# A two-layer spectral convolution: the second layer's start, its inputs and weights, and the ends of the inverse transform

### What does this kernel compute?

```python
def reference(x, w1, w2, w_re, w_im, idx0, idx1):
    # layer 0: kx in 0..31 and -32..-1, ky in 0..31, a matrix for each mode
    f = rfftn(gn(x), axes=(1, 2), norm='ortho')
    o = zeros_like(f)
    o[:, :32, :32] = einsum('bxyi,ioxy->bxyo', f[:, :32, :32], w1)
    o[:, -32:, :32] = einsum('bxyi,ioxy->bxyo', f[:, -32:, :32], w2)
    x = x + irfftn(o, s=(256, 256), axes=(1, 2), norm='ortho')
    # layer 1: the modes of a disc of radius 16, given by idx0 and idx1
    f = rfft2(gn(x), axes=(-3, -2))
    y = einsum('bfi,fio->bfo', f[:, idx0, idx1], w_re + 1j * w_im)
    o = zeros_like(f)
    o[:, idx0, idx1] = y
    return x + irfft2(o, axes=(-3, -2))
```

### What was edited?

The code of the mixing and that of the second layer become one block with no barrier between. The second layer's weights are packed to half the columns in four buffers, of which two are loaded during the mixing's first groups and two near its end; the modes of ky = 0 are settled for groups 0 to 4, 5, 6 and 7 apart, in VectorE's queue between the groups of the mixing (`zero_modes`). The second layer's inputs are kept in the upper half of the partitions as well (`keep_upper`), so that `inputs` works on 128 partitions in two operations in place of 64 in four. In the inverse transform, the first copies are shared between ScalarE and VectorE, the first two stores go in four and two parts, the last store in four, the last load in two, and the wait for the stores is moved to the block behind. The factor of two on the sum of products goes into the constant `gpq`. In the diff, code that only moves within the file is left out.

```diff
+        x2 = right_mem[:, 4096:8192].rearrange("p (s b r y) -> p s b r y", s=SLOTS, b=B, r=2)
+        y_half, x0_two, y0_new, prod0 = [right_mem[:, 512 * k:512 * k + 512] for k in range(4)]
...
+        WL = 2048
+        wl = [work_mem[:, at:at + WL].rearrange("p (h y r k o) -> p h y r k o", h=2, y=8, r=2, k=2)
+              for at in (4096, 6144, 0, 2048)]
+        xl = [work_mem[:, 8192 + 768 * k:8960 + 768 * k].rearrange("p (h y l b) -> p h y l b", h=2, y=8, l=3)
               for k in range(2)]
...
+                    hk = 2 * half
+                    pool.wait_ge(y_saved[hk], g + 2)
+                    nc.gpsimd.tensor_tensor(
+                        x2[0:64, 2 * g + half, :, :, :],
+                        tb[hk][0:64].rearrange("p b (r y) -> p b r y", r=2)[:, :, :, 0:8],
+                        spec[0:64, :, 2 * g + half, 0:32].rearrange("p b (r y) -> p b r y", r=2)[:, :, :, 0:8], ALU.add)
+                    nc.gpsimd.tensor_copy(t0[:, 2 * g + half, :, :], tb[hk][:, :, 0:32:16]).then_inc(t_used[hk], 1)
...
+                for hk in range(4):
+                    pool.wait_ge(wo_ready[hk], 2 * NGX)
+                nc.gpsimd.memset(work_mem[:, 0:2 * WL], 0.0).then_inc(wl_clear, 1)
...
+                for t in range(2):
+                    pool.dma_start(ring[t], x_p[0, 0, t]).then_inc(xd_in[t], 16)
+                pool.wait_ge(xs_ready, 1)
+                pool.dma_start(ring[2], x_p[B // 2, 0, 0]).then_inc(xd_in[2], 16)
...
             def _(sp):
-                with sp.Fori(1, NGX) as g:
+                def load_w(g):
                     for half in range(2):
                         for kh in range(2):
                             sp.wait_ge(wo_ready[2 * half + kh], 2 * g)
                         load_weights(sp, half, [(q, g + 8 * q if half == 0 else g * -1 + (32 - 8 * q)) for q in range(NQ)])
+                def load_v(n):
+                    for blk, half, m0, cnt in disc_runs(NGX - 1 - n, start):
+                        sp.dma_start(wl[n % 4][C * blk:C * blk + C, half, 0:cnt, :, blk % 2, :].rearrange("p y r o -> p (y r) o"),
+                                     v[m0:m0 + cnt].rearrange("m r i o -> i (m r) o")).then_inc(wl_in[n % 4], 16)
+                sp.wait_ge(wl_clear, 1)
+                load_v(0)
+                load_w(1)
+                load_v(1)
+                load_w(2)
+                for n, kx, ky in ((0, 0, R_DISC), (1, R_DISC, 0), (2, -R_DISC, 0)):
+                    sp.dma_start(ws[C * n:C * n + C, :, n, :],
+                                 v[start[kx] + ky].rearrange("r i o -> i r o")).then_inc(ws_in, 16)
+                with sp.Fori(3, NGX) as g:
+                    load_w(g)
+                sp.wait_ge(wl_clear, 2)
+                load_v(2)
+                load_v(3)
+                for n in range(4, NGX):
+                    sp.wait_ge(yl_ready[n % 2], n // 2 - 1)
+                    load_v(n)
...
-                                        wl[k][rows, half, y, r, 2 * yh:2 * yh + 2, :].rearrange("p k o -> p (k o)"),
+                                        wl[n % 4][rows, half, y, r, :, :].rearrange("p k o -> p (k o)"),
...
+                def keep_upper(g, half):
...
+                    nc.vector.tensor_tensor(
+                        x2[64:128, 2 * g + half, :, :, :], y_b[:, :, :, 8:16],
+                        tb[hk][0:64].rearrange("p b (r y) -> p b r y", r=2)[:, :, :, 8:16], ALU.add)
...
+                def zero_modes(lo, hi):
+                    slots, late = slice(2 * lo, 2 * hi), hi == NGX
+                    old, two, new, prd = [modes(m)[:, slots] for m in (y_half, x0_two, y0_new, prod0)]
...
+                    linked(dve, nc.vector.tensor_scalar(old, y_of, 0.5, None, ALU.mult))
...
+                    halves = [m.rearrange("p (g h b r) -> p h g b r", g=NGX, h=2, b=B)[:, :, lo:hi]
+                              for m in (y_half, y0_new)]
+                    pair = [P, 2, hi - lo, B]
+                    linked(dve, nc.vector.tensor_tensor(
+                        halves[1][:, :, :, :, 0], halves[0][:, 0, None, :, :, 0].to_broadcast(pair),
+                        halves[0][:, 1, None, :, :, 0].to_broadcast(pair), ALU.add))
...
+                    if not late:
+                        linked(dve, nc.vector.tensor_copy(y_of, new))
...
+                    linked(dve, nc.vector.tensor_tensor(prd, two, new, ALU.add))
...
+                    linked(dve, nc.vector.scalar_tensor_tensor(out=prd, in0=prd, scalar=0.5, in1=new,
+                                                               op0=ALU.mult, op1=ALU.mult))
+                    if late:
+                        linked(dve, nc.vector.tensor_reduce(qs_last[:, 4, :], prd.rearrange("p s b r -> p b s r"),
+                                                            AX.XY, ALU.add))
+                    else:
+                        to_second_layer(slots)
...
+                normalise(0, 0)
+                linked(dve, nc.vector.memset(rest, 0.0))
+                nc.vector.memset(work_mem[:, 2 * WL:4 * WL], 0.0).then_inc(wl_clear, 1)
+                normalise(0, 1)
+                account(0, 0)
...
+                normalise(1, 0)
+                account(0, 1)
+                with dve.Fori(1, NGX - 3) as g:
+                    body(g)
+                body(NGX - 3)
+                zero_modes(0, NGX - 3)
+                body(NGX - 2)
+                zero_modes(NGX - 3, NGX - 2)
+                normalise(NGX - 1, 1)
+                account(NGX - 1, 0)
+                zero_modes(NGX - 2, NGX - 1)
...
+                for kh in range(2):
+                    sums_of(NGX - 1, 1, kh)
+                    if kh == 0:
+                        keep_upper(NGX - 1, 1)
+                    products_of(NGX - 1, 1, kh)
+                    add_products(NGX - 1, 1, kh, qs_last[:, 2 + kh, :])
+                    if kh == 0:
+                        zero_modes(NGX - 1, NGX)
...
+                linked(dve, nc.vector.tensor_tensor(dc_new, dc[0:C], ps[0:C, 0:B], ALU.subtract))
+                linked(dve, nc.vector.tensor_tensor(qs_last[0:C, 5, :], dc_two, dc_new, ALU.add))
+                linked(dve, nc.vector.scalar_tensor_tensor(out=qs_last[0:C, 5, :], in0=qs_last[0:C, 5, :], scalar=0.5,
+                                                           in1=dc_new, op0=ALU.mult, op1=ALU.mult))
+                nc.vector.tensor_reduce(q_all, qs_last.rearrange("p n b -> p b n"), AX.X, ALU.add).then_inc(q_ready, 1)
...
+                last_two = slice(SLOTS - 2, SLOTS)
+                to_second_layer(last_two)
+                linked(dve, nc.vector.scalar_tensor_tensor(out=x2[0:C, 0, :, 0, 0], in0=dc_new, scalar=2.0, in1=dc_two,
+                                                           op0=ALU.mult, op1=ALU.add))
...
-                    for yh in range(2):
-                        for half in range(2):
-                            src = x2[0:64, 2 * g + half, :, :, 8 * yh:8 * yh + 8].rearrange("p b r y -> p r y b")
-                            dst = xl[k][64 * yh:64 * yh + 64, half, :, 1:3, :].rearrange("p y r b -> p r y b")
-                            last = nc.vector.tensor_tensor(dst, src, rs1[0:64, None, None, :].to_broadcast([64, 2, 8, B]),
-                                                           ALU.mult)
+                    for half in range(2):
+                        last = nc.vector.tensor_tensor(
+                            xl[k][:, half, :, 1:3, :].rearrange("p y r b -> p r y b"),
+                            x2[:, 2 * g + half].rearrange("p b r y -> p r y b"),
+                            rs1[:, None, None, :].to_broadcast([P, 2, 8, B]), ALU.mult)
                     last.then_inc(xl_pos[k], 1)
...
+                for j in (2, 3):
+                    save_transposed(dve, nc.vector.tensor_copy, 0, j, 0, (1,))
...
+        FIRST_PARTS, LAST_PARTS = (4, 2), (1, 4)
...
+                def store(p, n, t, parts=1):
+                    s, step = 2 * (n % 2) + t, 4 // parts
+                    for e in range(0, 4, step):
+                        last = e + step - 1
+                        sp.wait_ge(y_taken[last % 2], 16 * p + 4 * n + 2 * t + last // 2 + 1)
+                        cols = slice(1024 * e, 1024 * (last + 1))
+                        sp.dma_start(out_p[p + (B // 2) * (n % 2), n // 2, t][:, cols],
+                                     ring[s][:, cols]).then_inc(out_stored[s], 16)
+                for n in range(4):
+                    for t in range(2):
+                        store(0, n, t, FIRST_PARTS[t] if n == 0 else 1)
...
                 for n in range(4):
-                    sp.wait_ge(out_stored[n], 16 * B)
+                    for t in range(2):
+                        store(B // 2 - 1, n, t, LAST_PARTS[t] if n == 3 else 1)
...
                 for e in range(8):
-                    save_u(0, e)
+                    save_u(0, e, (0,))
...
+                def save_first(e):
+                    dve.wait_ge(u_banked[1], e + 1)
```

(177 more changed lines are left out.)

307 lines of the change are left out of this document (104 added, 203 removed).

### Where does the old version spend its time?

The page is one execution under the profiler, slowest core; times in us unless marked ns, Lnnn a source line. Parts: engine busy times, 40 slices in busy tenths (PEclk is TensorE's granted clock), DMA queues, the critical chain, the costliest instruction groups (busy, mean ns, idle before and its releaser), DMA issues. The chain is left out here.

```text
span 1300.5 us, 31882 instructions
## 1 busy us (share of the span) xinstructions
PE 1214.5 (93%) x13232; PEld 753.9 (58%) x13232; DVE 789.9 (61%) x1020; ACT 505.0 (39%) x783; POOL 530.1 (41%) x492
## 2 busy tenths in 40 slices
PE   4999999999999699956799999999999999999994
PEld 2565666566656599956655555555555555555541
DVE  5787877778686678877534444545445454454543
ACT  1444444444444689940234233142332414324210
POOL 6877777777776389961201021110201111011000
PEclk9999999999999899987899999999999999999998
DMA  9988888888888177726638999999999999999997
GB/s 361 348 330 340 345 306 342 334 315 340 329 347 227 34 131 129 142 40 174 173 137 343 424 419 426 426 426 426 426 424 423 423 426 428 427 420 423 426 426 315
DMA packets 147981, 425.99 MB, mean 328 GB/s; under 512 B 98304, under 2 KB 98432, under 8 KB 131504
## 3 DMA queue, kind: packets, MB, share of 16 engines
q1 hardware_dynamic: 138272, 288.71, 60.4%
q0 software_dynamic: 9616, 135.88, 25.3%
HBM read 290.35 MB, written 134.22 MB: 326 GB/s over the span
## 5 line engine op out<-in xcount | busy, mean ns | idle before, releaser
L1240 PE MATMUL ps<-work_mem,ct 128*128 128x512 f32 x1024 | 479.2, 607 | 6.2 <-DVE right_mem L1296 3.6
L684 DVE BATCH_NORM_STATS2 right_mem<-work_mem 128x512 f32 (+1 forms) x512 | 306.9, 679 | 103.6 <-DMA work_mem<-x 103.1
L1240 PEld LDWEIGHTS ps<-work_mem,ct 128*128 128x128 f32 x1024 | 182.5, 190 | 197.3 <-issue 144.1
L1296 DVE TENSOR_TENSOR right_mem<-ps,right_mem 128x1024 f32<-128x1024 f32 x128 | 156.4, 1224 | 224.0 <-PE ps L1240 173.2
L1267 ACT COPY work_mem<-ps 128x512 f32<-128x512 f32 x256 | 137.1, 589 | 355.0 <-PE ps L1225 355.0
L516 PE MATMUL ps<-work_mem,ct 128*32 128x512 f32 x1024 | 248.5, 606 | 0.0
L1296 DVE TENSOR_TENSOR left_mem<-ps,left_mem 128x1024 f32<-128x1024 f32 x128 | 156.6, 1224 | 110.6 <-PE ps L1240 106.8
L1225 PEld LDWEIGHTS ps<-ct,work_mem 64*128 64x128 f32 x2048 | 126.6, 191 | 96.8 <-issue 96.8
L474 POOL TENSOR_TENSOR right_mem<-work_mem 128x1024 f32<-128x1024 f32 x64 | 153.1, 2392 | 65.6 <-PE ps L524 47.0
L474 POOL TENSOR_TENSOR ct<-work_mem 128x1024 f32<-128x1024 f32 x64 | 153.4, 2397 | 38.8 <-PE ps L524 38.8
L1225 PE MATMUL ps<-ct,work_mem 64*128 64x128 f32 x2048 | 150.1, 288 | 5.2 <-PEq L945 4.7
(11 more groups left out here) (125 smaller groups left out, 1176.0 us busy)
## 6 DMA issues: line engine op xcount, KB each, us to landing
work_mem<-x SPq DMA_DIRECT2D x128, 1024.0 KB, 8.9
left_mem<-x POOLq DMA_DIRECT2D x32, 2048.0 KB, 14.4
right_mem<-x POOLq DMA_DIRECT2D x32, 2048.0 KB, 15.0
out<-left_mem SPq DMA_DIRECT2D x32, 2048.0 KB, 15.0
out<-right_mem SPq DMA_DIRECT2D x32, 2048.0 KB, 12.8
work_mem<-w SPq DMA_DIRECT2D x64, 256.0 KB, 4.5
work_mem<-v SPq DMA_DIRECT2D x40, 64.0 KB, 2.3
spec_mem<-idx POOLq DMA_DIRECT2D x2, 207.5 KB, 5.1
```

The costliest lines, as they stand in the source:

```text
L684: last = nc.vector.bn_stats(bn[:, 4 * i + 2 * k + wh, 6 * g:6 * g + 6], xr[:, 2 * wh:2 * wh + 2, :, CG * g:CG * g + CG])
L1240: last = nc.tensor.matmul(bank(2 * (e % 2) + d), bh[:, P * t:P * t + P], uu[:, 1024 * j + 512 * d:1024 * j + 512 * d + 512], start=True, s ...
L1296: nc.vector.tensor_tensor(piece, bank(2 * (e % 2), 2), piece, ALU.add).then_inc(y_taken[e % 2], 1)
```

### How long did it take before?

| | |
|---|---|
| time, median of 3 runs | 1300.1 us (1299.18 to 1306.97) |
| profiled execution: its own time | 1302.27 us |
| profiled execution: its span | 1300.5 us |
| TensorE busy | 1214.5 us (93%) |
| VectorE busy | 789.9 us (61%) |
| ScalarE busy | 505.0 us (39%) |
| GpSimd busy | 530.1 us (41%) |
| bytes moved by DMA, mean rate | 425.99 MB, 328 GB/s |

### Did it help?

Change in run time: +1.7%.

The changed kernel takes 1323.33 us (median of 4 runs, 1321.9 to 1325.49), the kernel before 1300.14 us. The ratio is 1.0168, with a 95% interval of 1.0131 to 1.0206: slower by 1.7%, where 25 us less had been forecast. The span of the profiled execution is 1320.4 us, 19.9 us more than before.

The account below looks back on a forecast made before the run. TensorE was taken to bound the mixing, TensorE and the transfers of x the inverse, with TensorE waiting between. Savings of 34 us less 9 lost gave 25 us saved: 1275 us, range 1264 to 1289.

Parts of the forecast that it names:

- VectorE's load in a half of the mixing: Mixing: VectorE waits only 1.85 us on TensorE in a half, so the added ky = 0 work doesn't fit.
- a strided copy of 4.0 us between the layers: Gap of 22.9 us between mixing and second layer: counted there with the barrier and a chain of small operations.
- The ky = 0 pieces: Mixing: TensorE waits about 6 us for normalised modes and 1 or 2 for the next group.
- The weights queued early: Mixing: TensorE waits 1 or 2 us for weights queued behind the second layer's.
- The gains: Join of the layers and inverse: 11, 10, 6 and about 7 us saved, 34 in all.
- The stretch between the layers: Mixing's last product to second layer's first: 22.9 us falls to an estimated 12, so 11 saved.
- the second layer: First product to last outputs: 48.3 us falls to 38 with inputs at 1.1 us per group, 10 saved.
- the way from its last outputs to the first product over kx: Start of the inverse: half the sixteen first copies go to VectorE, last transposed copies are shared, 6 us saved.
- the rest of the inverse: Later inverse: parts in the 11.6 us of storing behind the last addition and at the first store save about 7.
- The strongest way to the other side: Mixing: ky = 0 pieces and early weight loads stall every group about 4 us, 30 in all: 1306 us; slower, chance 0.04.

### Why was the prediction wrong?

The prediction said 1275 us: 34 us gained at the join of the two layers and in the inverse, 9 lost in the mixing. Measured were 1323.3 us against 1300.1.

**The step that failed: VectorE's load in a half of the mixing** (each of its eight groups has two halves). The forecast took the durations of VectorE's operations in the old trace as fixed, found 1.85 us of slack on VectorE in a half, and asked only what the new ky = 0 work would do to that slack. But the durations depended on GpSimd. The change cut GpSimd's bookkeeping in each half from one full addition and two copies to a quarter of the addition and one copy. Its next operations, a negation and an ordering of weights that both read SBUF (the on-chip memory that these engines work from; PSUM is the one that takes TensorE's results), thereby came to start beside VectorE's two normalise operations, which read both inputs from SBUF. VectorE had to wait: the pair took 6.04 us in place of 2.44, a half about 10 us in place of 7.6, and the mixing 168.4 us in place of 124.2. The forecast named no term for GpSimd at all.

A sign of it stood in the old trace. The forecast counted a strided copy of 4.0 us between the layers as the copy's own time. GpSimd ran a fill of 3.51 us beside it, and the copy ended 0.35 us after the fill; the copy of the same size back to the strided places took 0.62 us. That suggests that most of the 4.0 us was waiting; it was not tried apart.

**The main cause of the measured outcome is this collision.** Shown in three ways. With GpSimd's negation made to wait for the normalise operations, the changed kernel took 1297.1 us and not 1323.3, though only a wait had been added. With the small second input of the normalise operations put into PSUM, and GpSimd left as it was, it took 1298.2 us and the pair 2.09 us, beside the same GpSimd operations. And with GpSimd's shorter bookkeeping alone put into the old kernel, that went from 1302.1 to 1326.7 us. The Trainium skill, "SBUF — State Buffer", section "Who interferes with whom", says that a VectorE instruction with two inputs in SBUF contends with a GpSimd instruction that reads SBUF, and that one with at most one such input, outside the two-port modes, does not; the pair at 6.04 us with two and at 2.09 us with one agrees. Whether the operation with one SBUF input that took 4.53 us (below) ran in such a mode, no run here shows.

**The ky = 0 pieces**, the small VectorE operations that the change put between the groups of the mixing, were priced at 7 to 8 us of waiting, as the main loss. Cutting them to one group took off 8 to 9 us, but in the traces the mixing gained only 5.2 us of it and the stretch behind the mixing 5.3, so that this total is near the price is in part luck. Where GpSimd was made to wait, TensorE's two waits behind the pieces came to 5.34 and 2.09 us, near the price as well, though the added wait has a share in them. The mechanism was in part another: the first operation of the largest piece, which reads one input from SBUF, took 4.53 us because GpSimd was in its way too, and 0.50 us where GpSimd waited. The weights queued early were priced at 1 or 2 us; early in the mixing TensorE waited 3.10 us for an ordering of weights that had itself waited 4.3 us for their transfer.

**The gains were mostly there, 24.3 us where 34 had been named.** The stretch between the layers fell from 22.9 to 14.2 us (12 forecast; just ahead of it, the first operation of group 6's ky = 0 piece took 3.42 us beside a fill by GpSimd that the change had put there), the second layer from 48.3 to 40.5 (38 forecast), the way from its last outputs to the first product over kx from 18.9 to 15.0, so 3.8 saved and not 6, and the rest of the inverse from 640.2 to 636.3, so 3.9 saved and not 7. The inverse is full of products and transfers in both kernels (621 us of TensorE in 636 to 640), and 2.8 of the 3.9 us are the shorter tail behind the last addition (8.8 us in place of 11.6). What the parts at the first store are worth was not tried alone.

**The strongest way to the other side** was stated as stalls of 4 us in every group, 30 in all, from the ky = 0 pieces and early weight loads: 1306 us. Losses in every half did come from the third group on, and the mixing lost 44 us in all, but mainly from a cause that the forecast hadn't seen.

With the collision removed by the wait, the change is worth 0.4%, and not the 1.9% forecast. The mixing still takes 136.1 us against 124.2: 7.4 are the two waits of TensorE behind the ky = 0 pieces, 2.4 are pauses of 0.4 to 0.5 us between groups, and about 2 are products that ran slower behind the longer wait (512 of them in 17.0 us and not 15.1). The wait's own cost at the start, about 4.6 us, lies ahead of the mixing and comes on top.

### What carries over to other kernels?

A VectorE operation's time in a trace holds only for what GpSimd did beside it. Before work is taken off GpSimd, ask which of its operations will then start earlier, and whether VectorE is at that moment in an operation that can be held up: here one with two SBUF inputs, or a one-input copy or scaling from SBUF to SBUF. A wait that puts GpSimd behind kept its negation apart from both kinds; a small broadcast operand in PSUM helped the first kind only. An engine with time to spare can still be the one that keeps two others in step.

### What did the runs show of the hardware?

Once GpSimd was ahead, VectorE did not get in between its operations: one normalise operation lasted 5.07 us and ended 0.85 us after the last of four GpSimd operations in a row. The last of those four, and the VectorE operation:

```profile
530.78 5.07 DVE L1028 TENSOR_TENSOR work_mem<-spec_mem,small 128x512 f32<-128x512 f32 x1
...
532.53 2.47 POOL L780 TENSOR_TENSOR left_mem<-work_mem,ct 128x1024 f32<-128x1024 f32 x1
```

In the kernel before, VectorE did get in after one GpSimd operation, and the small copy behind it waited; a VectorE copy also got in between two GpSimd fills in a row (3.51 us, and 3.86 for the second). Which of the two gets the next turn is not settled by these runs, and wasn't tried apart.

VectorE's one-input copies and scalings from SBUF to SBUF were held up too, even by a GpSimd fill, which reads nothing; operations with two inputs beside such a fill were not. The first two rows are from the kernel before, the others from the changed kernel with GpSimd's negation made to wait:

```profile
574.38 3.51 POOL L951 MEMSET work_mem<- 128x4096 f32 x1
583.21 0.62 DVE L1086 COPY spec_mem<-work_mem 128x512 f32<-128x512 f32 x1
...
581.69 3.50 POOL L825 MEMSET work_mem<- 128x4096 f32 x1
581.91 0.39 DVE L1108 TENSOR_TENSOR right_mem<-right_mem 128x16 f32<-128x16 f32 x2
582.34 2.93 DVE L1117 COPY spec_mem<-right_mem 128x64 f32<-128x64 f32 x1
```

The copy of 2.93 us ended 0.08 us after the fill, where the same copy for another group took 0.23 (573.50); the two-input operations just before it took 0.39 us for two beside the fill, as they did without one (573.08). In the kernel before, the strided copy between the layers ran from 574.21 beside two GpSimd fills (a short one from 574.18 and the one shown) and took 4.03 us, against 0.62 for the copy back (line 1086).

VectorE seems to claim its turn before it starts. The start of the mixing in the changed kernel, timelines of GpSimd (its negation) and of VectorE (a fill of its own, and the normalise operations queued behind it):

```profile
447.25 4.27 POOL L788 TENSOR_TENSOR work_mem<-spec_mem,small 128x256 f32<-128x256 f32 x1
...
446.48 3.47 DVE L1151 MEMSET work_mem<- 128x4096 f32 x1 [0.92 <-DVE work_mem L1150]
...
449.87 2.49 DVE L1028 TENSOR_TENSOR work_mem<-spec_mem,small 128x512 f32<-128x512 f32 x2
```

And the same with the second input of the normalise operations in PSUM:

```profile
449.68 0.89 POOL L788 TENSOR_TENSOR work_mem<-spec_mem,small 128x256 f32<-128x256 f32 x1
...
449.26 3.47 DVE L1154 MEMSET work_mem<- 128x4096 f32 x1 [0.92 <-DVE work_mem L1153]
```

A negation by GpSimd took 4.27 us, from VectorE's fill into the normalise operations, and 0.89 us beside the same fill where those read PSUM. So VectorE's fill itself wasn't in the way; that an operation still in the queue already claims the way is an inference from these rows.

TensorE's clock fell with the waits. The granted clock, as a share of the higher of its two levels (2.4 GHz; the lower is 1.2), was 0.91 on average over the mixing of the changed kernel and 0.99 before: behind waits of about 2.5 us a half it fell at times (0.82 from 547.00 to 556.30), and some halves of 256 products took 9.0 to 9.2 us in place of 7.65. Where VectorE set the pace, this cost nothing that the runs can show apart; the last half, after which the mixing ends, took 9.13 us and so 1.5 us more.
